# Transformer layer: attention values with queries on partitions, a ones column beside V, squares queued five steps on, six PSUM banks

## The chip, the cores and the metric

The kernel runs on the 8 cores of one Trainium2 chip, one batch element of 2048 rows on each, with no exchange between them. A time is in device microseconds and is that of the slowest core. Engines are named as in the profile: PE is TensorE (matmuls), PEld its weight loads, DVE VectorE, ACT ScalarE, POOL GpSimd and SP SyncE (these two only issue transfers here).

## The reference

```python
x = x + layernorm(attention(layernorm(x)))      # x: (8, 2048, 4096), 32 query heads, 8 KV heads, D = 128
x = x + layernorm(ffn(layernorm(x)))
# attention
q, k, v = split(x @ w_in.T)                     # then rotary embedding of q and k
probs = softmax(where(causal, q @ k.T / sqrt(128), -1e30))
out = (probs @ v) @ w_out.T
# ffn
routing = softmax(x @ gate_w.T)                 # 8 experts
in_scale, out_scale = routing @ in_channel_scale, routing @ out_channel_scale
out = (x * in_scale) @ sign(weight).T * out_scale + bias
```

## The kernel before, in words

Every engine has one queue, filled in the order in which the Python code calls `pe`, `act`, `dve` and `load`. An instruction that waits holds up all that stands behind it on its engine.

The backbone is `main()`: the projections and the FFN as one stream of 14336 matmuls of 512 columns, cut into 3584 steps of four. Steps 1 to 1536 are Q, K and V (`pass_qk`, `pass_c`) for two halves of the rows, steps 1537 to 2048 the first half of the output projection, to 2560 its second half, and the rest the FFN. A group of 32 matmuls (8 steps) fills a PSUM bank. Between steps, `Side` objects put in the work of the other stages, each spread evenly over a range of steps: attention of row blocks 0 and 1 over steps 802 to 1512 (beside Q, K and V of the second half), attention of blocks 2 and 3 over 1538 to 2040 (beside the output projection), layer norms 2 and 3 over 2058 to 3050, the final norm of the first half over 3092 to 3480. `at(n, f)` calls f at step n.

A row block `tb` has 512 queries. For each head, `attention` goes over key tiles of 128: `scores` multiplies K with Q into one of two banks (`RB`, by `next_s`), so keys lie on partitions and queries along the row; ACT takes the exponential into a tile `pt`; DVE masks the 128 columns on the diagonal with `tri`. Three tiles later (`LAG`) `values` multiplies V as weights with `pt` as the moving operand, adding up in one bank of `VB`. DVE adds all `pt` tiles of a head in `accf`; at the end of a head (`finish`) a matmul with `ones` sums `accb` over partitions, ACT copies the sums, DVE takes a reciprocal of 128x512 and multiplies the bank of values with it into `ast`, which SP stores to `As`.

In `pass_qk`, `rope` follows each group of 32 matmuls: DVE makes three products from the bank and adds them into `qst` or `k_sb`, and at once ACT squares that (`qsq`) and SP stores Q. The matmul with `ones` on the squares (`norm`) comes 13 steps later.

In `pass_c`, a pass of 128 matmuls (32 steps) takes four banks from `next_m` and goes over four chunks `c` of the contraction, in each over four row tiles `j`, so that the last quarter of the pass finishes one bank every 8 matmuls. In the FFN `out_scale` puts a small matmul (`ocs`) ahead of each of these last four, into a bank of `VB`, and ACT copies it to `osb`; `evac_f` multiplies the finished bank with `osb` (DVE `yt`), adds the bias, takes statistics, and stores `yst` or keeps `yk`. The bank is free after `yt`. ACT also turns each FFN weight tile into signs (`wsl<-wsl`), 15 steps after its load was issued.

Of the kernel before, what the change touches and what calls it, by code (L numbers as in the profile page):

```python
# [6 lines left out]
F32 = mybir.dt.float32  # L7
BF16 = mybir.dt.bfloat16
# [183 lines left out]
def build_program():  # L192
# [28 lines left out]
    R0, R1, R2 = BASE, BASE + 32 * K, BASE + 64 * K  # L221
    K0, V0, K1, V1 = (BASE + (96 + 16 * i) * K for i in range(4))
    W0 = BASE + 160 * K
    F0 = BASE + 192 * K
    al = nc.alloc_sbuf_tensor_at
# [75 lines left out]
    def next_m():  # L301
        turn["m"] += 1
        return MB[(turn["m"] - 1) % 4]

# [137 lines left out]
    def rope(b, tok, kind, h, tb):  # L442
# [19 lines left out]
        t_free[0] = [d]  # L462
        sq = act(f_act(qsq[n][:, :], dst, AF.Square), [d] + qsq_free[n])
        if kind == "q":
            q_tok[tb, h] = load("sync", Qs[tb, h], dst, f"qs{qs}", [d])
            qst_free[qs] = [q_tok[tb, h], sq]

        def norm():
            nbk = next_m()
            tk = pe(f_mm(nbk.f, ones[:, :], qsq[n][:, :]), [sq, c_one] + nbk.free, sig=True)  # L470
# [36 lines left out]
    def pass_c(g, kind, i, tb, c_inner):  # L507
# [30 lines left out]
    def evac_v(i, tb, j, b, tk):  # L538
        off = ((tb % 2) * 4 + j) * 1024 + i * 512
        ev = act(f_acopy(v_sb[tb // 2][:, off:off + 512], b.f), [tk] + kv_over[tb // 2])  # L540
        b.free = [ev]
        v_ready[tb // 2] = [ev]

# [58 lines left out]
    def attention(lo, hi):  # L602
# [4 lines left out]
        for k in range(lo, hi):  # L607
            tb, h = heads[k]
            diag = [3, 2, 1, 0] if tb else [0, 1, 2, 3]
            tiles = [(kc, 0) for kc in range(4 * tb)] + [(4 * tb + j, j) for j in diag]  # L610
            for n, (kc, j) in enumerate(tiles):
                items.append((k, tb, h, kc, j, n, n == len(tiles) - 1))
        state = {}
        accs = {}
        acc = {}

        def scores(it):
            k, tb, h, kc, j, n, last = it
            qn = k % 4
            if n == 0:  # L620
# [12 lines left out]
            b.free = [ex]  # L633
            if kc >= 4 * tb:
                ex = dve(f_tt(pt[s][:, c0:c0 + 128], pt[s][:, c0:c0 + 128], tri[:, :], ALU.mult),
                         [ex, tc[1]])

            pa = state[n - 1, k][0] if n else None
            u = None
            ab = accb[k % 2]  # L640
            if n == 1:
                if c0:
                    dve(f_vcopy(accf[:, 0:c0], pt[pa][:, 0:c0]), [ex] + accf_free[0])
                u = dve(f_tt(accf[:, c0:512], pt[pa][:, c0:512], pt[s][:, c0:512], ALU.add),
                        [ex] + accf_free[0])
                state[0, k][2] = u
            elif n and not last:
                u = dve(f_tt(accf[:, c0:512], accf[:, c0:512], pt[s][:, c0:512], ALU.add), [ex, acc[k]])
            elif last:
                if c0:  # L650
                    dve(f_vcopy(ab[:, 0:c0], accf[:, 0:c0]), [acc[k]] + accb_free[k % 2])
                u = dve(f_tt(ab[:, c0:512], accf[:, c0:512], pt[s][:, c0:512], ALU.add),
                        [ex, acc[k]] + accb_free[k % 2])
                accf_free[0] = [u]
            acc[k] = u
            state[n, k] = [s, ex, u]

        def values(it):
            k, tb, h, kc, j, n, last = it
            s, ex, u = state[n, k]  # L660
            c0 = j * 128
            vb = VB[k % 2]
            vo = (kc % 8) * 1024 + (h // 4) * 128
            w = [ex] + v_ready[kc // 8]
            if n == 0:
                w = w + vb.free
            tk = pe(f_mm(vb.f[:, c0:512], v_sb[kc // 8][:, vo:vo + 128], pt[s][:, c0:512],
                         n == 0, last), w, sig=True)
            pt_free[s] = [tk, u]
            if last:  # L670
                finish(k, tb, h, tk, vb, u)

        def finish(k, tb, h, tk, vb, u):
            m = k % 2
            b = next_s()
            xs = pe(f_mm(b.f, ones[:, :], accb[m][:, :]), [u] + b.free, sig=True)
            accb_free[m] = [xs]
            ln = act(f_acopy(sums[m][:, :], b.f), [xs] + rec_free[m])
            b.free = [ln]
# [3 lines left out]
            vb.free = [nv]  # L683
            rec_free[m] = [nv]
            st = load("sync", As[tb, :, h * 512:(h + 1) * 512], ast[n][:, :], f"as{n}", [nv])
            ast_free[n] = [st]
            as_tok[tb] = latest(as_tok.get(tb, []), [st])

        for n in range(len(items) + LAG):
            if n < len(items):  # L690
                scores(items[n])
            if n >= LAG:
                values(items[n - LAG])
            yield 0.3 + (512 - items[min(n, len(items) - 1)][4] * 128) / 512

    def att_total(tbs):
        return sum(32 * ((4 * tb) * 1.3 + 4 * 0.3 + 2.5) for tb in tbs) + LAG

# [150 lines left out]
    osb_tok = {}  # L849
    osb_free = [[], []]  # L850
    yst_free = [[] for _ in yst]
# [11 lines left out]
    def out_scale(i, tb, j):  # L863
# [120 lines left out]
    for s in range(4):  # L984
        w_load(0, s, [loaded[0][3]] if s else [])
    load_tables(0, [])
    load_tables(1, [])
# [28 lines left out]
    def ln1_b4():  # L1016
# [27 lines left out]
    def after_attention():  # L1044
# [4 lines left out]
        load_consts()  # L1049

    def o2_gone():
        o2_over[0] = latest(*[o2_free["b", n] for n in range(len(o2b))])
        osb_free[0] = osb_free[1] = bia_free[0] = o2_over[0]
        for n in range(len(yst)):
            yst_free[n] = o2_over[0]
# [118 lines left out]
```

How the kernel before makes its waits and increments, by code:

```python
        def f(e, make=make, tgt=tgt, pairs=tuple(pairs)):  # L122
            for (h, v) in pairs:
                e.wait_ge(h, v)
            i = make(e)
            if tgt is not None:
                i.then_inc(*tgt)
# [19 lines left out]
    def wait(self, eng, toks):  # L147
        pairs = tuple((self.sem[t[0]][0], t[1]) for t in toks)
        self.q[eng].append(lambda e, pairs=pairs: [e.wait_ge(h, v) for (h, v) in pairs])
```

## Time and profile before

| | |
|---|---|
| median of 3 runs | 4518.11 us (4515.8 to 4521.88) |
| the profiled execution | 4516.76 us |
| span of its slowest core, core 0 | 4515.0 us (others from 4483.6) |
| PE busy | 3961.6 us, 88% |
| DVE busy | 2708.6 us, 60% |
| ACT busy | 1585.4 us, 35% |
| granted TensorE clock, core 0 | 0.958 |

A page of the profile gives busy time by engine, the costliest groups of instructions with the idle time just before them and what ended it, and the chain of work that ended last. PE's busy time counts a matmul from start to its end in the array, and neighbours overlap; how fast a stream runs is read from the distance of starts. Names such as `ps<-blk_r,wsl` stand for out<-moving,weights, without buffer numbers.

### The profile page before, as it was taken

What the parts mean: (1) busy time and instruction counts of PE and PEld (TensorE: products, weight loads), DVE (VectorE), ACT (ScalarE), POOL (GpSimd) and SP (SyncE); (2) the same over time, 40 slices, a digit from 0 to 9 for tenths busy, and PEclk for the clock granted to TensorE, in tenths of its full rate; (3) what the DMA queues carried; (4) which work ended last, traced back from release to release, by engine and by line L of the source; (5) the groups of instructions that cost most, each with busy time, mean ns of one, the idle gap of its engine ahead of it and who ended that gap; (6) DMA issues with size and microseconds to landing.
All of it is one profiled execution on the core that took longest, in us unless ns stands there. A gap on an engine that the chain in (4) does not pass through costs nothing.

```text
span 4515.0 us, 58416 instructions; the slowest of 8 cores (4483.6 to 4515.0 us)
## 1 busy us (share of the span) xinstructions
PE 3961.6 (88%) x18992; PEld 1762.3 (39%) x18992; DVE 2708.6 (60%) x4130; ACT 1585.4 (35%) x2341; POOL 137.5 (3%) x263
## 2 busy tenths in 40 slices
PE   3999999877788889988889999999997889998994
PEld 2444444433334334433334444444443334343341
DVE  6504556778777676588888887334344556433325
ACT  1111111222233223466666665221233334343433
POOL 0000000000000000000000000000000000000001
PEclk7999999998999999999999999999998999999996
DMA  7445556533324324533333334876756566677769
GB/s 192 84 87 104 109 109 124 115 76 71 70 64 92 70 50 75 142 67 68 68 64 64 64 63 100 212 186 161 180 122 149 147 134 160 129 165 169 184 135 270
DMA packets 174967, 529.81 MB, mean 117 GB/s; under 512 B 19664, under 2 KB 94544, under 8 KB 141904
## 3 DMA queue, kind: packets, MB, share of 16 engines
q0 software_dynamic: 37296, 252.26, 32.7%
q1 hardware_dynamic: 137376, 273.80, 19.6%
q8 instruction: 161, 2.64, 0.2%
q14 instruction: 134, 1.10, 0.1%
HBM read 635.63 MB, written 125.83 MB: 169 GB/s over the span
## 4 chain that ended last, share of the span: by engine, by line
PE 48%; DVE 23%; DMA 16%; issue 8%; ACT 4%; SPq 1%; DVEq 1%; ACTq 0%; POOL 0%; POOLq 0%
PE ps L28 47%; DVE rec L68 6%; DVE accf L48 5%; DMA o<-out2s 4%; DMA out<-xfc 4%; DVE t L48 3%; ACT pt L36 3%; DVE bn L72 2%; DMA x<-xin 1%; DMA bia<-bias_in 1%; DMA wsl<-wffn 1%; PE ps L32 1%; DMA Qs<-qst 1%; DVE qst L48 1%; SPq L84 1%
## 5 line engine op out<-in xcount | busy, mean ns | idle before, releaser
L28 PE MATMUL ps<-wsl,blk_r 128*128 128x512 bf16 x7168 | 1692.1, 383 | 37.3 <-DVE yt L48 25.6
L28 PE MATMUL ps<-blk_r,wsl 128*128 128x512 bf16 x5120 | 1228.5, 389 | 5.1 <-DVE t L48 4.1
L28 PEld LDWEIGHTS ps<-wsl,blk_r 128*128 128x128 bf16 x7168 | 689.6, 98 | 857.0 <-issue 100.9
L36 ACT ACTIVATE pt<-ps,qmx 128x512 bf16<-128x512 f32 (+3 forms) x1280 | 758.1, 620 | 615.9 <-PE ps L28 550.8
L28 PEld LDWEIGHTS ps<-blk_r,wsl 128*128 128x128 bf16 x5120 | 509.0, 100 | 601.4 <-issue 62.1
L48 DVE TENSOR_TENSOR accf<-accf,pt 128x512 f32<-128x512 f32 (+3 forms) x896 | 533.9, 596 | 122.2 <-ACT pt L36 42.1
L28 PE MATMUL ps<-qb,k_sb 128*128 128x512 bf16 (+3 forms) x1280 | 448.3, 351 | 150.9 <-ACT pt L36 144.3
L28 PE MATMUL ps<-wsl,blk_kv 128*128 128x512 bf16 x2048 | 484.4, 387 | 41.4 <-DVE yt L48 40.3
L28 PE MATMUL ps<-pt,v_sb 128*128 128x512 bf16 (+3 forms) x1280 | 444.9, 352 | 72.1 <-DVE pt L48 72.1
L68 DVE RECIPROCAL rec<-sums 128x512 f32<-128x512 f32 x128 | 428.3, 3346 | 7.0 <-ACT sums L44 7.0
L36 ACT ACTIVATE qsq<-qst 128x512 bf16<-128x512 bf16 x128 | 80.5, 629 | 746.5 <-DVE qst L48 739.7
L36 ACT ACTIVATE wsl<-wsl 128x4096 bf16<-128x4096 bf16 x64 | 231.0, 3615 | 266.8 <-DMA wsl<-wffn 266.7
L28 PEld LDWEIGHTS ps<-wsl,blk_kv 128*128 128x128 bf16 x2048 | 190.4, 99 | 286.7 <-issue 91.8
L28 PEld LDWEIGHTS ps<-qb,k_sb 128*128 128x128 bf16 x1280 | 126.0, 98 | 336.2 <-issue 210.0
L48 DVE TENSOR_TENSOR t<-ps,cosb 128x512 f32<-128x512 f32 x160 | 110.0, 687 | 226.3 <-PE ps L28 226.0
L48 DVE TENSOR_TENSOR t<-ps,sinb 64x512 f32<-64x512 f32 x320 | 220.3, 688 | 10.0
L72 DVE BATCH_NORM_STATS2 bn<-o 128x6 f32<-128x512 bf16 x128 | 78.1, 679 | 233.9 <-DMA o<-out2s 233.9
L28 PEld LDWEIGHTS ps<-pt,v_sb 128*128 128x128 bf16 x1280 | 125.9, 98 | 229.4 <-issue 110.0
L48 DVE TENSOR_TENSOR yt<-ps,osb 128x512 f32<-128x512 f32 x128 | 86.9, 679 | 180.1 <-ACT osb L44 95.0
L72 DVE BATCH_NORM_STATS2 bn<-x 128x6 f32<-128x512 f32 x256 | 162.4, 682 | 47.8 <-DMA x<-xin 41.9
L48 DVE TENSOR_TENSOR pt<-pt,tri 128x128 bf16<-128x128 bf16 x512 | 112.5, 220 | 114.1 <-ACT pt L36 113.3
L44 ACT CAST osb<-ps 128x512 bf16<-128x512 f32 x128 | 73.6, 582 | 231.8 <-PE ps L28 120.0
(82 smaller groups left out, 2156.5 us busy)
## 6 DMA issues: line engine op xcount, KB each, us to landing
wsl<-wqk POOLq DMA_DIRECT2D x80, 1024.0 KB, 10.0
x<-xin SPq DMA_DIRECT2D x128, 512.0 KB, 9.2
wsl<-wout POOLq DMA_DIRECT2D x64, 1024.0 KB, 10.9
wsl<-wffn POOLq DMA_DIRECT2D x64, 1024.0 KB, 12.5
x2s<-x SPq DMA_DIRECT2D x64, 512.0 KB, 7.9
wsl<-wv POOLq DMA_DIRECT2D x16, 1024.0 KB, 10.6
Qs<-qst SPq DMA_DIRECT2D x128, 128.0 KB, 2.9
qb<-Qs SPq DMA_DIRECT2D x128, 128.0 KB, 2.3
```

Source lines behind the costliest of these rows:

```text
L28: return lambda e: e.matmul(out, lhsT, rhs, start=start, stop=stop)
L32: return lambda e: e.transpose(out, in_, ident)
L36: return lambda e: e.activation(out, in_, func, bias=bias, scale=scale)
L44: return lambda e: e.copy(out, in_)
L48: return lambda e: e.tensor_tensor(out, a, b, op=op)
L68: return lambda e: e.reciprocal(out, in_)
L72: return lambda e: e.bn_stats(out, in_)
L84: return lambda e: e.dma_start(out=out, in_=in_)
```

## The change

**Values.** `values` now takes 128-column pieces of `pt` as weights and moves V, so queries come to lie on partitions. V has a 129th column of ones beside each head's 128, and that column of the result is the sum of the probabilities. A full tile is four matmuls of 129 columns in place of one of 512; the four query pieces of a head share the two banks of `VB`, where before each head had one of them. `scaled` takes the reciprocal of two columns and multiplies, per bank; `turned` transposes the head's 128x512 result back with four matmuls, and DVE copies it to `ast`. `accf`, `accb`, the matmul with `ones` and ACT's copy of the sums are gone. The values of a head's first three tiles are issued together, two tiles later than before; diagonal tiles go in rising order in all blocks.

**Squares.** `square` (with the store of Q) is queued five steps after `rope`.

**Banks.** From step 2046 on `next_m` goes round six banks. `out_scale` uses `next_s`, comes at the third chunk (`c == 2`) and has four `osb`; `yst` has three buffers in place of five.

```diff
@@ -219,26 +219,29 @@
+    VN = 129
+    VBYTES = 8 * 8 * VN * 2
...
-    v_sb = [al(f"v_sb{i}", [128, 8 * 1024], BF16, offset=o) for i, o in enumerate((V0, V1))]
+    v_sb = [al(f"v_sb{i}", [128, 64 * VN], BF16, offset=o) for i, o in enumerate((V0, V1))]
...
-    pt = [al(f"pt{i}", [128, 512], BF16, offset=R1 + (4 + i) * K) for i in range(8)]
-    accf = al("accf", [128, 512], F32, offset=R1 + 12 * K)
-    accb = [al(f"accb{i}", [128, 512], BF16, offset=R1 + (14 + i) * K) for i in range(2)]
-    sums = [al(f"sums{i}", [128, 512], F32, offset=R1 + (16 + 2 * i) * K) for i in range(2)]
-    rec = [al(f"rec{i}", [128, 512], F32, offset=R1 + (20 + 2 * i) * K) for i in range(2)]
+    pt = [al(f"pt{i}", [128, 512], BF16, offset=R1 + (4 + i) * K) for i in range(10)]
+    an = [al(f"an{i}", [128, 512], BF16, offset=R1 + (14 + i) * K) for i in range(2)]
+    rec = [al(f"rec{i}", [128, 4], F32, offset=R1 + (16 + i) * K) for i in range(2)]
@@ -283,9 +286,9 @@
-    osb = [small(f"osb{i}", [128, 512], BF16, K) for i in range(2)]
+    osb = [small(f"osb{i}", [128, 512], BF16, K) for i in range(4)]
...
-    yst = [small(f"yst{i}", [128, 512], BF16, K) for i in range(5)]
+    yst = [small(f"yst{i}", [128, 512], BF16, K) for i in range(3)]
@@ -300,7 +303,7 @@
-        return MB[(turn["m"] - 1) % 4]
+        return MB[(turn["m"] - 1) % len(MB)]
@@ -460,14 +463,21 @@
-        sq = act(f_act(qsq[n][:, :], dst, AF.Square), [d] + qsq_free[n])
-        if kind == "q":
-            q_tok[tb, h] = load("sync", Qs[tb, h], dst, f"qs{qs}", [d])
-            qst_free[qs] = [q_tok[tb, h], sq]
+        due = []
+
+        def square():
+            if not due:
+                due.append(act(f_act(qsq[n][:, :], dst, AF.Square), [d] + qsq_free[n]))
+                if kind == "q":
+                    q_tok[tb, h] = load("sync", Qs[tb, h], dst, f"qs{qs}", [d])
+                    qst_free[qs] = [q_tok[tb, h], due[0]]
+
+        at(step[0] + 5, square)
 
         def norm():
+            square()
@@ -514,7 +524,7 @@
-            if kind == "f" and c == 3:
+            if kind == "f" and c == 2:
                 out_scale(i, tb, j)
@@ -536,10 +546,17 @@
+    def ones_in(half):
+        col = v_sb[half].ap().rearrange("p (a b) -> p a b", b=VN)[:, :, 128:129]
+        v_one[half] = [dve(f_set(col, 1.0), kv_over[half])]
@@ -606,18 +622,16 @@
-            diag = [3, 2, 1, 0] if tb else [0, 1, 2, 3]
...
+            for kc in range(4 * tb + 4):
+                items.append((k, tb, h, kc, max(0, kc - 4 * tb)))
@@ -631,70 +645,79 @@
...
-            elif n and not last:
-                u = dve(f_tt(accf[:, c0:512], accf[:, c0:512], pt[s][:, c0:512], ALU.add), [ex, acc[k]])
...
         def values(it):
...
-            tk = pe(f_mm(vb.f[:, c0:512], v_sb[kc // 8][:, vo:vo + 128], pt[s][:, c0:512],
-                         n == 0, last), w, sig=True)
...
+            for n in list(range(j + 1, 4)) + [j]:
+                vb = VB[n // 2]
...
+                if n == j:
+                    w = w + [mk]
+                tk = pe(f_mm(vb.f[:, (n % 2) * VN:(n % 2 + 1) * VN], pt[s][:, n * 128:(n + 1) * 128], v,
+                             first, n % 2 == 1 and kc == 4 * tb + n), w, sig=(n == j))
+            pt_free[s] = [tk]
+            if kc - 4 * tb in (1, 3):
+                scaled(k, (kc - 4 * tb) // 2, tk)
+
+        def scaled(k, m, tk):
...
+            rc = dve(f_rcp(rc3, v3[:, :, 128:129]), [tk] + rec_free[k % 2])
+            nv = dve(f_tt(an[k % 2][:, m * 256:(m + 1) * 256].rearrange("p (a b) -> p a b", b=128),
+                          v3[:, :, 0:128], rc3.broadcast_to([128, 2, 128]), ALU.mult),
+                     [tk, rc] + an_free[k % 2])
+            vb.free = [nv]
+            norm[k] = nv
+
+        def turned(k):
+            tb, h = heads[k]
             b = next_s()
-            xs = pe(f_mm(b.f, ones[:, :], accb[m][:, :]), [u] + b.free, sig=True)
...
-            ln = act(f_acopy(sums[m][:, :], b.f), [xs] + rec_free[m])
...
-            rc = dve(f_rcp(rec[m][:, :], sums[m][:, :]), [ln])
+            for n in range(4):
+                tk = pe(f_tr(b.h[:, n * 128:(n + 1) * 128], an[k % 2][:, n * 128:(n + 1) * 128], ident[:, :]),
+                        ([norm[k]] + b.free) if n == 0 else (), sig=(n == 3))
...
-            nv = dve(f_tt(ast[n][:, :], vb.f, rec[m][:, :], ALU.mult), [tk, rc] + ast_free[n])
...
+            ev = dve(f_vcopy(ast[n][:, :], b.h[:, 0:512]), [tk] + ast_free[n])
+            b.free = [ev]
...
+        for n, it in enumerate(items):
+            k, tb, h, kc, j = it
+            at_n = n + LAG + max(0, 2 - kc)
+            todo.setdefault(at_n, []).append(lambda it=it: values(it))
+            if kc == 4 * tb + 3:
+                todo.setdefault(at_n + 3, []).append(lambda k=k: turned(k))
@@ -865,9 +888,9 @@
-        n = fin["os"] % 2
+        n = fin["os"] % 4
         fin["os"] += 1
-        b = VB[n]
+        b = next_s()
@@ -1048,9 +1073,14 @@
+    def more_banks():
+        MB.extend(VB)
...
+    at(2046, more_banks)
```

Where a square stands on ACT: the exponentials (`pt`) around two squares of the first attention half, of before and then of the change.

```order
L36 ACTIVATE pt_66<-ps,qmx 128x512
L44 COPY sums_76<-ps 128x512
L36 ACTIVATE pt_67<-ps,qmx 128x512
L36 ACTIVATE qsq_128<-qst_124 128x512
L36 ACTIVATE pt_68<-ps,qmx 128x128
```

```order
L36 ACTIVATE pt_66<-ps,qmx 128x512
L36 ACTIVATE pt_67<-ps,qmx 128x384
L36 ACTIVATE qsq_127<-qst_123 128x512
L36 ACTIVATE pt_68<-ps,qmx 128x256
L36 ACTIVATE pt_69<-ps,qmx 128x128
```

The square still stands among the exponentials, now five steps behind the `rope` whose result it reads (that one is on DVE), and the copy of the sums is gone.

The seam of two heads on PE in the second attention half (`wsl,blk_r` is the backbone, `qb,k_sb` scores, `ident,an` the transposes), before:

```order
L28 MATMUL ps<-pt_66,v_sb_51 128x384
L28 MATMUL ps<-wsl_54,blk_r_43 128x512 x4
L28 MATMUL ps<-qb_61,k_sb_48 128x512
L28 MATMUL ps<-pt_67,v_sb_51 128x512
L28 MATMUL ps<-accb_73,ones 128x512
L28 MATMUL ps<-wsl_54,blk_r_43 128x512 x4
```

and after:

```order
L28 MATMUL ps<-qb_61,k_sb_48 128x512
L28 MATMUL ps<-v_sb_51,pt_71 128x129
L28 MATMUL ps<-qb_61,k_sb_48 128x512
L28 MATMUL ps<-wsl_54,blk_r_43 128x512 x4
L28 MATMUL ps<-qb_61,k_sb_48 128x512 x2
L32 MATMUL ps<-ident,an_74 128x128 x4
L28 MATMUL ps<-v_sb_50,pt_72 128x129 x4
L28 MATMUL ps<-v_sb_50,pt_73 128x129 x4
L28 MATMUL ps<-v_sb_50,pt_64 128x129 x4
```

Two or three scores now follow each other without values between them, then the four transposes and the twelve value matmuls of three tiles.

The last quarters of an FFN pass on PE, before:

```order
L28 MATMUL ps<-wsl_54,blk_kv_47 128x512 x32
L28 MATMUL ps<-ocs,rt_90 128x512
L28 MATMUL ps<-wsl_55,blk_kv_47 128x512 x8
L28 MATMUL ps<-ocs,rt_90 128x512
L28 MATMUL ps<-wsl_55,blk_kv_47 128x512 x8
```

and after:

```order
L28 MATMUL ps<-ocs,rt_89 128x512
L28 MATMUL ps<-wsl_54,blk_kv_47 128x512 x8
L28 MATMUL ps<-ocs,rt_89 128x512
L28 MATMUL ps<-wsl_54,blk_kv_47 128x512 x8
L28 MATMUL ps<-ocs,rt_89 128x512
```

The `ocs` matmuls moved from the fourth chunk (`wsl` 55) to the third (`wsl` 54), 32 backbone matmuls earlier.

## Rows read from the trace of the kernel before

**Rows 1.** Windows by stage: length, busy us (instructions) per engine, PEclk, DMA share, GB/s.

```profile
180.00:689.00 509.00, 503.87 (x2423) 231.70 (x2422) 217.92 (x322) 60.65 (x94) 18.48 (x35) 1.00 0.54 100
850.00:1747.00 897.00, 729.83 (x3261) 323.67 (x3260) 673.40 (x1076) 256.78 (x472) 21.27 (x40) 0.93 0.35 74
1747.00:1872.00 125.00, 124.96 (x598) 57.68 (x596) 57.60 (x89) 42.04 (x77) 4.22 (x8) 1.00 0.47 98
1872.00:2802.00 930.00, 824.46 (x3869) 363.61 (x3868) 802.81 (x1214) 603.94 (x1019) 16.37 (x31) 1.00 0.34 72
```

**Rows 2.** Timeline in the first attention half: start us, length us, instruction, [idle before].

```profile
1200.20 3.35 DVE L68 RECIPROCAL rec<-sums 128x512 f32<-128x512 f32 x1
...
1208.01 0.63 ACT L36 ACTIVATE qsq<-qst 128x512 bf16<-128x512 bf16 x1 [7.50 <-DVE qst L48]
...
1209.36 0.58 PE L28 MATMUL ps<-qb,k_sb 128*128 128x512 bf16 x1 [3.00 <-ACT pt L36]
```

**Rows 3.** Forms on PE, 850:1747: count, busy us, mean ns, idle before and releaser.

```profile
L28 PE MATMUL ps<-qb,k_sb 128*128 128x512 bf16 x163 | 64.7, 397 | 23.9 <-ACT pt L36 20.6 <-DMA qb<-Qs 3.1
...
L28 PE MATMUL ps<-accb,ones 128*128 128x512 bf16 x57 | 23.6, 413 | 32.1 <-ACT pt L36 31.9
...
L28 PE MATMUL ps<-qb,k_sb 128*128 128x384 bf16 x58 | 20.2, 348 | 52.1 <-ACT pt L36 52.1
...
L28 PE MATMUL ps<-qb,k_sb 128*128 128x256 bf16 x58 | 16.6, 287 | 31.0 <-ACT pt L36 31.0
...
L28 PE MATMUL ps<-qb,k_sb 128*128 128x128 bf16 x58 | 13.2, 228 | 22.4 <-ACT pt L36 22.4
```

**Rows 4.** Forms on ACT, 850:1747, same columns.

```profile
L36 ACT ACTIVATE qsq<-qst 128x512 bf16<-128x512 bf16 x61 | 38.4, 629 | 323.2 <-DVE qst L48 323.2
```

**Rows 5.** Forms on PE, 1872:2802, same columns.

```profile
L28 PE MATMUL ps<-qb,k_sb 128*128 128x512 bf16 x704 | 265.3, 379 | 14.7 <-ACT pt L36 13.7
...
L28 PE MATMUL ps<-pt,v_sb 128*128 128x512 bf16 x704 | 261.9, 379 | 0.0
...
L28 PE MATMUL ps<-accb,ones 128*128 128x512 bf16 x64 | 24.2, 378 | 12.0 <-ACT pt L36 11.5 <-DVE accb L48 0.5
...
L28 PE MATMUL ps<-pt,v_sb 128*128 128x128 bf16 x64 | 13.8, 216 | 72.1 <-DVE pt L48 72.1
```

**Rows 6.** Timeline of PE around 842 us.

```profile
841.41 1.89 PE L28 MATMUL ps<-blk_r,wsl 128*128 128x512 bf16 x8
843.14 0.61 PE L32 MATMUL ps<-ident,xl 128*128 128x128 bf16 x8
843.59 1.68 PE L28 MATMUL ps<-blk_r,wsl 128*128 128x512 bf16 x7
```

**Rows 7.** Timeline of PE around 3450 us.

```profile
3450.80 0.95 PE L28 MATMUL ps<-gate,blk_r 128*128 128x8 bf16 x32
```

**Rows 8.** The page, costliest groups of the whole run.

```profile
L28 PEld LDWEIGHTS ps<-pt,v_sb 128*128 128x128 bf16 x1280 | 125.9, 98 | 229.4 <-issue 110.0
...
L48 DVE TENSOR_TENSOR accf<-accf,pt 128x512 f32<-128x512 f32 (+3 forms) x896 | 533.9, 596 | 122.2 <-ACT pt L36 42.1
...
L68 DVE RECIPROCAL rec<-sums 128x512 f32<-128x512 f32 x128 | 428.3, 3346 | 7.0 <-ACT sums L44 7.0
...
L48 DVE TENSOR_TENSOR t<-ps,sinb 64x512 f32<-64x512 f32 x320 | 220.3, 688 | 10.0
...
L48 DVE TENSOR_TENSOR pt<-pt,tri 128x128 bf16<-128x128 bf16 x512 | 112.5, 220 | 114.1 <-ACT pt L36 113.3
```

**Rows 9.** Waits of the whole run: us in total, times, longest.

```profile
PE ps L28 <- DVE yt L48: 65.9, 20, 18.2
...
PE ps L28 <- ACT osb L44: 47.0, 9, 9.3
```

**Rows 10.** Tile yst: landing of its stores.

```profile
DMA to landing us min/median/max: 1.9/2.7/22.8
```

**Rows 11.** The page, DMA issues: count, KB each, median us to landing.

```profile
Qs<-qst SPq DMA_DIRECT2D x128, 128.0 KB, 2.9
```

More of the change, by code:

```diff
@@ L221, in build_program @@
     R0, R1, R2 = BASE, BASE + 32 * K, BASE + 64 * K
-    K0, V0, K1, V1 = (BASE + (96 + 16 * i) * K for i in range(4))
-    W0 = BASE + 160 * K
-    F0 = BASE + 192 * K
+    VN = 129
+    VBYTES = 8 * 8 * VN * 2
+    K0 = BASE + 96 * K
+    V0 = K0 + 16 * K
+    K1 = V0 + VBYTES
+    V1 = K1 + 16 * K
+    W0 = V1 + VBYTES
+    F0 = W0 + 32 * K
     al = nc.alloc_sbuf_tensor_at
@@ L462, in rope @@
         t_free[0] = [d]
-        sq = act(f_act(qsq[n][:, :], dst, AF.Square), [d] + qsq_free[n])
-        if kind == "q":
-            q_tok[tb, h] = load("sync", Qs[tb, h], dst, f"qs{qs}", [d])
-            qst_free[qs] = [q_tok[tb, h], sq]
+        due = []
[6 more added lines that the diff above has]
+        at(step[0] + 5, square)
         def norm():
+            square()
             nbk = next_m()
-            tk = pe(f_mm(nbk.f, ones[:, :], qsq[n][:, :]), [sq, c_one] + nbk.free, sig=True)
+            tk = pe(f_mm(nbk.f, ones[:, :], qsq[n][:, :]), [due[0], c_one] + nbk.free, sig=True)
             qsq_free[n] = [tk]
@@ L608, in attention @@
             tb, h = heads[k]
-            diag = [3, 2, 1, 0] if tb else [0, 1, 2, 3]
[L610 to L615, printed above, removed]
+            for kc in range(4 * tb + 4):
+                items.append((k, tb, h, kc, max(0, kc - 4 * tb)))
+        todo = {}
+        made = {}
+        norm = {}
         def scores(it):
-            k, tb, h, kc, j, n, last = it
+            k, tb, h, kc, j = it
             qn = k % 4
-            if n == 0:
+            if kc == 0:
                 q_load(k + 3)
@@ L673, in finish @@
-        def finish(k, tb, h, tk, vb, u):
-            m = k % 2
-            b = next_s()
-            xs = pe(f_mm(b.f, ones[:, :], accb[m][:, :]), [u] + b.free, sig=True)
-            accb_free[m] = [xs]
-            ln = act(f_acopy(sums[m][:, :], b.f), [xs] + rec_free[m])
-            b.free = [ln]
-            rc = dve(f_rcp(rec[m][:, :], sums[m][:, :]), [ln])
+            made[k, kc] = (s, ex, mk)
+        def values(it):
+            k, tb, h, kc, j = it
+            s, ex, mk = made.pop((k, kc))
+            vo = ((kc % 8) * 8 + h // 4) * VN
+            v = v_sb[kc // 8][:, vo:vo + VN]
+            tk = None
+            opened = set()
+            for n in list(range(j + 1, 4)) + [j]:
+                vb = VB[n // 2]
+                first = kc == 0 and n // 2 not in opened
+                opened.add(n // 2)
+                w = [ex] + v_ready[kc // 8]
+                if kc == 0:
+                    w = w + vb.free
+                if n == j:
[5 more added lines that the diff above has]
+                scaled(k, (kc - 4 * tb) // 2, tk)
@@ L681, in finish @@
+        def turned(k):
+            tb, h = heads[k]
+            b = next_s()
+            tk = None
+            for n in range(4):
+                tk = pe(f_tr(b.h[:, n * 128:(n + 1) * 128], an[k % 2][:, n * 128:(n + 1) * 128], ident[:, :]),
+                        ([norm[k]] + b.free) if n == 0 else (), sig=(n == 3))
+            an_free[k % 2] = [tk]
+            rec_free[k % 2] = [norm[k]]
             n = k % 3
-            nv = dve(f_tt(ast[n][:, :], vb.f, rec[m][:, :], ALU.mult), [tk, rc] + ast_free[n])
@@ L683, in finish @@
-            vb.free = [nv]
-            rec_free[m] = [nv]
-            st = load("sync", As[tb, :, h * 512:(h + 1) * 512], ast[n][:, :], f"as{n}", [nv])
+            ev = dve(f_vcopy(ast[n][:, :], b.h[:, 0:512]), [tk] + ast_free[n])
+            b.free = [ev]
+            st = load("sync", As[tb, :, h * 512:(h + 1) * 512], ast[n][:, :], f"as{n}", [ev])
             ast_free[n] = [st]
             as_tok[tb] = latest(as_tok.get(tb, []), [st])
-        for n in range(len(items) + LAG):
+        for n, it in enumerate(items):
+            k, tb, h, kc, j = it
+            at_n = n + LAG + max(0, 2 - kc)
+            todo.setdefault(at_n, []).append(lambda it=it: values(it))
+            if kc == 4 * tb + 3:
+                todo.setdefault(at_n + 3, []).append(lambda k=k: turned(k))
@@ L690, in attention @@
+        n = 0
+        while n < len(items) or todo:
             if n < len(items):
                 scores(items[n])
-            if n >= LAG:
-                values(items[n - LAG])
+            for f in todo.pop(n, ()):
+                f()
             yield 0.3 + (512 - items[min(n, len(items) - 1)][4] * 128) / 512
+            n += 1
     def att_total(tbs):
-        return sum(32 * ((4 * tb) * 1.3 + 4 * 0.3 + 2.5) for tb in tbs) + LAG
+        return sum(32 * ((4 * tb) * 1.3 + 4 * 0.3 + 2.5) for tb in tbs) + 6
@@ L849, in build_program @@
     osb_tok = {}
-    osb_free = [[], []]
+    osb_free = [[] for _ in osb]
     yst_free = [[] for _ in yst]
@@ L985, in build_program @@
         w_load(0, s, [loaded[0][3]] if s else [])
+    ones_in(0)
     load_tables(0, [])
@@ L1026, in ln1_b4 @@
         kv_over[1] = p.now("sT", "sV")
+        ones_in(1)
     LN1 = 10
@@ L1049, in after_attention @@
         load_consts()
+    def more_banks():
+        MB.extend(VB)
     def o2_gone():
         o2_over[0] = latest(*[o2_free["b", n] for n in range(len(o2b))])
-        osb_free[0] = osb_free[1] = bia_free[0] = o2_over[0]
+        bia_free[0] = o2_over[0]
+        for n in range(len(osb)):
+            osb_free[n] = o2_over[0]
         for n in range(len(yst)):
```

45 lines of the change are left out of this document (11 added, 34 removed).

## The prediction

> **What bounds the kernel now.** I first cut the run into its stages with the view of windows, and asked in each how much of PE's time is matmuls that start as early as they can. In a stream at the full clock eight matmuls of 512 columns start 1.73 us before what follows them, 216 ns each, and eight transposes of 128 columns, each with weights of its own, take 0.45 us, 56 ns each [rows 6]; 384 and 256 columns in proportion are 162 and 109 ns. That gives each stage a floor.
>
> In the first attention half (850 to 1747 us) PE starts 3261 matmuls [rows 1]. Scores of the three narrow widths are 58 each [rows 3] and values as many, 348. The other 2913 at 0.216 make 629.2 us, the narrow ones 116 × (0.162 + 0.109 + 0.056) = 37.9. The floor is 667 us of 897, so **230 us are lost**. In the second half (1872 to 2802) it is 3869 − 6 × 64 = 3485 wide ones, 752.8 us, and 128 × (0.162 + 0.109 + 0.056) = 41.9, together 795 of 930: **135 us lost**. Beside them stand two stages that lose next to nothing: Q without attention, where PE is busy 503.9 of 509 us, and the last of V with attention, 124.96 of 125 [rows 1]. So neither `rope` nor attention alone holds PE up, but the two together, and attention at its denser rate in the second half.
>
> What ends the waits differs. In the first half they are scores and sums that wait for ACT: 20.6 + 31.9 + 52.1 + 31.0 + 22.4 = 158 us [rows 3]; the granted clock is 0.93 there [rows 1], so a seventh of the time ran at 1.2 GHz, half of 126 us, 63 us lost, after such waits. ACT itself is busy only 257 us, and stands idle 323 us ahead of 61 squares, 5.3 us each, waiting for DVE's sum of `rope` [rows 4]. The timeline shows the chain in one place: a reciprocal holds DVE 3.35 us, `rope` comes late behind it, the square keeps ACT idle 7.5 us with exponentials queued behind it, and PE's next scores find no bank for 3.0 us [rows 2]. In the second half no squares exist; there 72 us are values of a diagonal tile that wait for DVE's mask, and 27 us scattered waits, nearly all for ACT [rows 5]. DVE is busy 803 of 930 us [rows 1] with additions of 596 ns and reciprocals of 3346 ns [rows 8], and the mask stands behind them.
>
> **The change, part by part.**
>
> *Values on PE.* A head in block tb has 16 tb + 10 pieces of 128 queries, over 32 heads of four blocks 4352 in place of 1280 matmuls, each with weights of its own. What is 512 wide becomes four of 129. Nothing of this shape runs in the kernel before; the nearest row below is the transposes at 56 ns [rows 6], above it would be a weight load that doesn't hide, 98 ns by itself [rows 8], after which the matmul runs, 98 + 56 = 154 ns. I take 56: the transposes also load 128x128 weights each time, and 32 gate matmuls of 8 columns, with a 128x128 load each, take 0.95 us together, 30 ns apiece [rows 7], so a load hides in less. Then a full tile costs 224 in place of 216 ns, a 384 one 168 for 162, a 256 one 112 for 109. First half: 163 × 8 + 58 × (6 + 3) ns = 1.8 us, and four transposes per head in place of one `ones` matmul, 57 × 8 ns = 0.5; second half 704 × 8 + 64 × (6 + 3 + 8) = 6.7 us. In all **+9 us** on PE.
>
> The Trainium skill, page "TensorE: Matmul & The Clock Gate", section "Back-to-back issue gap", speaks against this: a stream of load and matmul pairs at 128 columns goes at about 81 ns a matmul there. The trace's 56 ns disagree [rows 6]. By the page 4352 × 25 ns = 109 us come on top, and the sum below would be 4320, an estimate.
>
> *DVE and ACT.* Additions, large reciprocals and the last product go. In come per head two small reciprocals, two products of 256 columns and one copy; between the mask's 220 ns and the 690 of a 512-column operation I take 0.4 us each, 2 us a head. In the second half DVE keeps its 256 masks (56 us) and gains 64 × 2 = 128: 184 us in place of 803. Even at 0.69 us each it stays under 280. So the masks are on time, and a masked piece is now the last matmul of its tile. ACT's copies of the sums leave too; even with all of its 604 us [rows 1] in a stage of 850 ACT has room, so PE becomes the bound there.
>
> *Squares.* Five steps are 20 matmuls, 4.3 us, and with the attention between them 667/612 = 1.09 us a step, 5.4 us. `rope` is four operations of 0.69 us [rows 8], some 3 us from the end of its group; without reciprocals and additions ahead of it DVE should be at most 1.5 us behind. The sum is there when ACT comes to the square. Cover for the move: the `norm` matmul comes 13 steps after `rope`, so 8 remain for a square of 0.63 us. The store of Q moves with it on SP: its buffer is written again 16 steps on, 11 steps or 12 us remain for a landing of 2.9 us [rows 11]; what stands behind on SP are loads of Q three heads ahead.
>
> *What stays lost.* First half: nothing as the lower end is 10 us (1 to 2%, as Q without attention); upper end 100, if `rope` still delays masks, the two `VB` banks or the transposes. I take 30, nearer the stages that lose nothing. Second half: at a seam of heads two or three scores follow each other with no values between; an instruction on ACT takes 0.59 us on average [rows 1], the two `RB` banks are then both full, and the transposes wait for one. I put 0.7 us to each of 64 heads, with a little for copies on ACT 50 us; ends 15 and 95 (the waits not ended by masks were 63).
>
> So 850 to 1747 becomes 667 + 2 + 30 = 699, **−198 us**; 1872 to 2802 becomes 795 + 7 + 50 = 852, **−78 us**.
>
> *Six banks.* With four, a bank of the FFN must be free 24 matmuls, 5.2 us, after its last; with six the next pass starts on two others and the slack grows by 16 matmuls, 3.5 us. PE waits 20 times for `yt`, 65.9 us, longest 18.2 [rows 9]. If only the longest kept its rest of 14.7 us, 51 would go; if nothing, 0. Most are short, a few long ones come from DVE waiting for a load and keep their rest: **−30 us**. Of the 47 us that `ocs` waits for ACT [rows 9] I count nothing: `ocs` still has two banks, now shared with the layer norms. Three `yst` could make DVE wait for a store; the median landing of 2.7 us [rows 10] is covered by the 5.2 us between a buffer's uses, the longest, 22.8, is not. For this part I keep −80 to +20.
>
> The ones column is two DVE fills far ahead of use; V's evacuation writes the same elements.
>
> **Sum.** 4516.8 (profiled execution; the median shown is 1.3 higher) − 198 − 78 − 30 = **4211 us**.
>
> **Rivals.** *Weight loads set the pace* at 98 ns: 4352 × 42 = 183 us more, 4394. For it: one load per 129 columns; against it the transposes and the gate. Chance 0.05. *Loads don't hide at all*, because `pt` as weights arrives just in time: 154 ns, 4352 × 98 = 426 us more, 4637, **slower than before**. It decides from 56 + 306/4352 = 126 ns a matmul. Chance 0.03. *The square still waits*: DVE is late for other reasons (`rope`, masks and the new products) and half of the first half's gain is missing: 4310. For it: DVE still has 3.4 us of `rope` and `norm` every 8 steps. Chance 0.10. *Seams cost more*, 1 us on each of the 121 heads counted, since one set of `VB` banks serves all heads and must be emptied by DVE before the next head's values: 4332. Against it: three tiles lie between. Chance 0.08. *More comes back*: the lower ends, 20 + 35 + 35 us: 4121. Chance 0.05. The forecast, with 4160 to 4270 of its own, keeps 0.69.
>
> **The numbers.** The range 4120 to 4335 takes in the forecast, the late square and the seams, and leaves out 0.08 above and what of the lower case lies under 4120. About 0.2%, 9 us, is what a measurement can tell here; all cases but one lie far below, so faster is 0.95, same 0.01, slower 0.04.
>
> **What would show it.** Right: squares no longer have idle time ahead of them on ACT; the granted clock of the first half goes to about 1; no wait of values for masks; DVE under 300 us in the second half; four value matmuls start within 0.23 us. Wrong: value matmuls over 80 ns apart, or scores that wait for ACT or DVE at each seam for over 1.5 us, or `yst` waiting for stores. Stages: 700, 850, and the FFN some 30 us shorter.

## The result, and the profile after

The changed kernel is faster: ratio to the kernel before **0.9273, 95% interval 0.9246 to 0.9300**. Two executions took 4186.63 and 4193.31 us; the first is the profiled one, whose rows follow, those of its slowest core 3 where nothing else is said. The forecast was 4211 us. In other executions, whatever the kernel, some cores show a lower granted clock and run longer: ratios leave these out, and the rows of e1, e2 and e10 come from a core that kept its clock in the stages shown.

| stage (backbone steps) | before | forecast | after |
|---|---|---|---|
| Q without attention (80 to 640) | 509 | 509 | 517 |
| first attention half (802 to 1414) | 897 | 699 | 676 |
| second attention half (1538 to 2040) | 930 | 852 | 855 |
| all the rest of the profiled execution | 2181 | 2151 | 2139 |
| profiled execution | 4516.8 | 4211 | 4186.6 |

The stages of before are those of [rows 1]; those of after are the windows below, cut at the same backbone steps. The row of the rest is what is left of the profiled execution. Its forecast holds the −30 us of the six banks.

The page, changed kernel: span, and busy time with share and instructions of each engine.

```profile
span 4184.8 us, 61634 instructions; the slowest of 8 cores (4163.6 to 4184.8 us)
...
PE 3895.5 (93%) x22448; PEld 1901.6 (45%) x22448; DVE 1736.6 (41%) x3300; ACT 1524.4 (36%) x2213; POOL 137.1 (3%) x263
```

The windows of the changed kernel, columns as in [rows 1]: Q without attention, first half, second half.

```profile
180.00:697.00 517.00, 506.37 (x2425) 232.82 (x2424) 218.01 (x322) 61.07 (x94) 18.47 (x35) 0.99 0.51 99
854.00:1530.00 676.00, 671.91 (x4089) 347.88 (x4088) 386.74 (x908) 237.13 (x418) 21.11 (x40) 0.99 0.46 97
1656.00:2511.00 855.00, 824.96 (x6360) 472.37 (x6359) 160.34 (x576) 567.72 (x956) 15.85 (x30) 1.00 0.34 78
```

Read them against [rows 1] in three columns. PE: the first half leaves 4 us of 676 without a matmul, where it was 167 of 897; the second 30 of 855, where it was 106 of 930. DVE: 387 in place of 673, and 160 in place of 803 us. Granted clock: 0.99 in the first half, where it was 0.93. In the clock's own records of the kernel before it stands at its lower level, 1.2 GHz, in 29 pieces of this window, 123 us in all, and ahead of each of them PE had waited; in the changed kernel there is one such piece, 6.8 us, which begins 3 us into a wait of 4.1 us for a square. At half the clock the difference is worth up to 58 of the 221 us by which the half got shorter, an estimate.

The forms on ACT and DVE in the first half (columns as in [rows 3]): the squares of [rows 4], and what took the place of the large reciprocals and additions of [rows 8].

```profile
L36 ACT ACTIVATE qsq<-qst 128x512 bf16<-128x512 bf16 x61 | 38.0, 622 | 5.3 <-DVE qst L48 4.8
```

```profile
L48 DVE TENSOR_TENSOR an<-ps,rec 128x256 bf16<-128x256 f32 x115 | 48.9, 425 | 12.5 <-DVE rec L68 0.7
...
L60 DVE COPY ast<-ps 128x512 bf16<-128x512 bf16 x57 | 24.1, 423 | 0.0
...
L68 DVE RECIPROCAL rec<-ps 128x2 f32<-128x2 f32 x115 | 18.9, 164 | 29.2 <-PE ps L28 29.2
```

Ahead of 61 squares ACT now stands idle 5.3 us in all, 323 before. A head costs DVE two reciprocals of 164 ns, two products of 425 and one copy of 423, 1.6 us.

The forms on PE in the second half, to be held against [rows 5].

```profile
L28 PE MATMUL ps<-v_sb,pt 128*128 128x129 bf16 x3200 | 301.5, 220 | 0.0
...
L28 PE MATMUL ps<-qb,k_sb 128*128 128x512 bf16 x704 | 259.2, 379 | 9.7 <-ACT pt L36 9.0
...
L32 PE MATMUL ps<-ident,an 128*128 128x128 bf16 x256 | 24.5, 217 | 17.6 <-ACT pt L36 16.9 <-DVE an L48 0.5
```

No value matmul waits any more; the 72 us for masks are gone. What waits most is the first transpose of a head, 17.6 us in 64 heads, then scores, and what ends the transposes' waits is ACT's `pt`, not the product `an` that they read: it is the bank that is late. The masks on DVE in the second half, before and then after, show why the values no longer wait for them:

```profile
L48 DVE TENSOR_TENSOR pt<-pt,tri 128x128 bf16<-128x128 bf16 x256 | 56.2, 219 | 0.0
```

```profile
L48 DVE TENSOR_TENSOR pt<-pt,tri 128x128 bf16<-128x128 bf16 x256 | 57.8, 226 | 476.2 <-ACT pt L36 471.5 <-issue 0.4
```

Before, DVE came to every mask straight from other work; now it stands idle until the exponential is there. The order of the diagonal tiles and the place of the masked piece in its tile changed too, and no run takes these apart from the lighter DVE.

The timeline of one seam of heads shows the late bank.

```profile
2209.45 2.62 ACT L36 ACTIVATE pt<-ps,qmx 128x512 bf16<-128x512 f32 x4 [0.51 <-PE ps L28]
...
2210.32 0.38 PE L28 MATMUL ps<-qb,k_sb 128*128 128x512 bf16 x1
...
2210.86 0.38 PE L28 MATMUL ps<-qb,k_sb 128*128 128x512 bf16 x1 [0.16 <-ACT pt L36]
...
2211.63 0.38 PE L32 MATMUL ps<-ident,an 128*128 128x128 bf16 x4 [0.40 <-ACT pt L36]
2211.85 0.85 PE L28 MATMUL ps<-v_sb,pt 128*128 128x129 bf16 x12
```

The scores and the transposes share the two `RB` banks, and both are still being read by exponentials.

The price of a full tile, in the timeline: a run of four value matmuls between two scores.

```profile
2203.85 0.38 PE L28 MATMUL ps<-qb,k_sb 128*128 128x512 bf16 x1
2204.07 0.39 PE L28 MATMUL ps<-v_sb,pt 128*128 128x129 bf16 x4
2204.29 0.33 PE L28 MATMUL ps<-qb,k_sb 128*128 128x384 bf16 x1
```

The four start at 2204.07 and what follows them at 2204.29: 0.22 us, about 55 ns each.

The waits of the whole run that answer to [rows 9], and one that grew: us in total, times, longest.

```profile
PE ps L28 <- DVE yt L48: 29.9, 4, 10.1
...
PE ps L32 <- DVE o L52: 25.0, 6, 7.8
...
PE ps L28 <- ACT osb L44: 43.2, 6, 31.6
```

The waits for `yt` fall from 65.9 us in 20 to 29.9 in 4. The waits of the layer norms' transposes for DVE (`o`) are 25.0. The waits for `osb` are about as long as before, but one of them, 31.6 us in the last pass, makes up most; the stage in which it lies (from step 3480 on) takes 177 us on this core, 183 before. There ACT and DVE wait for loads of `xtc`; that these set the stage's pace is a reading, which no run tests.

### The profile page after: what moved, and what is told of

Its sections match the earlier page's. It is cut to its first block, busy times and chain, and to the rows that moved or that the text cites. A ratio compares the mean times of both kernels' runs of the same rounds, so it can differ in the third digit from the quotient of the medians.

```text
span 4184.8 us, 61634 instructions; the slowest of 8 cores (4163.6 to 4184.8 us)
## 1 busy us (share of the span) xinstructions
PE 3895.5 (93%) x22448; PEld 1901.6 (45%) x22448; DVE 1736.6 (41%) x3300; ACT 1524.4 (36%) x2213; POOL 137.1 (3%) x263
## 4 chain that ended last, share of the span: by engine, by line
PE 76%; DMA 12%; DVE 6%; issue 3%; ACT 3%; SPq 1%; DVEq 0%; ACTq 0%; POOLq 0%; POOL 0%
PE ps L28 74%; DMA out<-xfc 3%; DMA o<-out2s 3%; PE ps L32 2%; DVE bn L72 2%; DMA x<-xin 2%; ACT pt L36 1%; DMA xtc<-x2s 1%; DMA ys<-yst 1%; DMA out<-xtc 1%; DMA Qs<-qst 1%; DVE yt L48 1%; DVE t L48 1%; SPq L84 1%; DVE yst L48 1%
## 5 line engine op out<-in xcount | busy, mean ns | idle before, releaser
L28 PE MATMUL ps<-blk_r,wsl 128*128 128x512 bf16 x5120 | 1186.7, 380 | 6.0 <-DVE t L48 3.2
L28 PEld LDWEIGHTS ps<-wsl,blk_r 128*128 128x128 bf16 x7168 | 673.1, 98 | 742.1 <-issue 58.1
L28 PEld LDWEIGHTS ps<-blk_r,wsl 128*128 128x128 bf16 x5120 | 490.5, 98 | 554.1 <-issue 13.9
L28 PE MATMUL ps<-qb,k_sb 128*128 128x512 bf16 (+3 forms) x1280 | 436.7, 347 | 12.5 <-ACT pt L36 11.8
L28 PE MATMUL ps<-v_sb,pt 128*128 128x129 bf16 x4352 | 409.1, 220 | 0.0
L28 PEld LDWEIGHTS ps<-v_sb,pt 128*128 128x128 bf16 x4352 | 316.6, 98 | 134.5 <-issue 0.6
L36 ACT ACTIVATE mv<-mv,epsc 128x1 f32<-128x1 f32 x64 | 18.9, 295 | 401.2 <-DVE mv L76 401.1
L64 DVE TENSOR_REDUCE qmx<-ps 128x1 f32<-128x512 f32 x128 | 88.3, 690 | 106.8 <-PE ps L28 106.7
```

What stands on the lines that cost most here:

```text
L28: return lambda e: e.matmul(out, lhsT, rhs, start=start, stop=stop)
L36: return lambda e: e.activation(out, in_, func, bias=bias, scale=scale)
L64: return lambda e: e.reduce_max(out, in_, axis=AX.X, negate=negate)
```

## The experiments

Each kernel is the one before or the changed one with an edit, of which the lines that matter are shown (`...` stands for the others). Ratios are to the kernel before, run beside it on the same chip.

**e1: the squares alone.** The kernel before with `square` queued five steps on, and nothing else of the change.

```diff
-        sq = act(f_act(qsq[n][:, :], dst, AF.Square), [d] + qsq_free[n])
...
+        at(step[0] + 5, square)
```

> The kernel before, with only the square and the store of Q queued five steps after rope. If the square's place on ACT is what makes PE wait in the first attention half, that half (897 us from step 802 to step 1414) falls to about 720 and the run to about 4340. If what counts is DVE's load (reciprocals and additions ahead of rope and the masks), which stays here, the square goes on waiting or the values wait for masks, the half keeps over 830 us and the run stays over 4450. The second attention half (929 us) and the FFN should not move in either case.

Ratio 0.9658 (0.9626 to 0.9691). The window of the first half, and two forms in it.

```profile
850.00:1599.00 749.00, 691.26 (x3255) 315.49 (x3253) 661.18 (x1072) 264.32 (x470) 21.27 (x40) 0.98 0.42 88
```

```profile
L36 ACT ACTIVATE qsq<-qst 128x512 bf16<-128x512 bf16 x61 | 38.4, 629 | 92.9 <-DVE qst L48 92.7
...
L28 PE MATMUL ps<-pt,v_sb 128*128 128x128 bf16 x58 | 12.7, 218 | 32.7 <-DVE pt L48 32.7
```

The first half goes from 897 to 749 us, −148, between the two cases of the expectation. The squares still keep ACT idle for 93 us, because DVE with its additions and large reciprocals is later than five steps, and masked tiles now wait for DVE as they did in the second half of the kernel before.

**e2: the values alone, square in its old place.** The changed kernel with the square right behind `rope`.

```diff
-        at(step[0] + 5, square)
+        square()
```

> The changed kernel with the square and the store of Q put back directly behind rope. If the square's place counts, the first attention half goes from 676 us to over 780 and the run to over 4290. If the unloaded DVE alone does it, rope's sum comes some 3 us after its group, ACT waits 3 us at most, the half stays under 710 and the run under 4225. The 5 to 8 us that Q without attention lost with the change should come back (509 against 517 us).

Ratio 0.9436 (0.9396 to 0.9477). The window of the first half, and forms on ACT and PE in it.

```profile
843.00:1582.00 739.00, 680.68 (x4090) 344.84 (x4089) 391.31 (x908) 229.96 (x418) 21.11 (x40) 1.00 0.44 90
```

```profile
L36 ACT ACTIVATE qsq<-qst 128x512 bf16<-128x512 bf16 x61 | 38.4, 629 | 219.2 <-DVE qst L48 199.2 <-DVE rec L68 20.0
...
L28 PE MATMUL ps<-qb,k_sb 128*128 128x512 bf16 x165 | 63.0, 382 | 21.8 <-ACT pt L36 18.6 <-DMA qb<-Qs 3.1
...
L32 PE MATMUL ps<-ident,an 128*128 128x128 bf16 x228 | 22.0, 219 | 15.6 <-ACT pt L36 15.4 <-DVE pt L48 0.3
```

739 us, −158. DVE is busy only 391 of them, and ACT still stands idle 219 us ahead of squares: with a light DVE it is the square's place in the queue that costs, since ACT comes to it while `rope` is being computed. Each part alone takes off 148 and 158 us, both together 221: 85 us of the lost time could be had by either.

**e3: the FFN part alone.** The kernel before with six banks, `out_scale` at the third chunk, four `osb`, three `yst`.

```diff
...
-            if kind == "f" and c == 3:
+            if kind == "f" and c == 2:
...
+    def more_banks():
+        MB.extend(VB)
...
```

> The kernel before, with only the FFN's part: six banks from step 2046, out_scale at the third chunk with four osb in the banks of next_s, three yst. If this part is worth what the stages after step 2058 gained in the changed kernel (some 40 us), the run is about 4478 to 4488; if those gains came from another arrival of loads and stores after a shorter attention, it stays within 10 us of 4518. The two attention halves should not move.

Ratio 0.9949 (0.9920 to 0.9978): 23 us less, between 10 and 36, again between the two cases of the expectation. The two attention halves don't move. Two waits of the whole run.

```profile
PE ps L28 <- DVE yt L48: 31.9, 4, 12.7
...
PE ps L32 <- DVE o L52: 23.9, 6, 8.6
```

Both are close to the changed kernel's 29.9 and 25.0, so they come from this part; in the kernel before, PE waited 65.9 us for `yt` and 10.3 us ahead of the transposes that read `o`.

**e4: each value matmul twice.** Sums and values are both doubled by it, so their quotient is the same; PE does 4352 more matmuls.

```diff
-                tk = pe(f_mm(vb.f[:, (n % 2) * VN:(n % 2 + 1) * VN], pt[s][:, n * 128:(n + 1) * 128], v,
-                             first, n % 2 == 1 and kc == 4 * tb + n), w, sig=(n == j))
...
+                pe(f_mm(out, piece, v, first, False), w)
+                tk = pe(f_mm(out, piece, v, False, n % 2 == 1 and kc == 4 * tb + n), (), sig=(n == j))
```

> The changed kernel with every value matmul issued twice, so that sums and values are both doubled and their ratio stays: 4352 more matmuls of 129 columns, each with a weight load. If PE is the bound in both attention halves and such a matmul costs 56 ns, the run grows by 244 us to about 4432. At 81 ns it would grow by 352 to 4540. If ACT or the latency of scores and exponentials bounds the second half, part of it hides and the growth stays under 200.

Ratio 0.9768 (0.9739 to 0.9796). The windows of both halves, and the timeline at a full tile.

```profile
854.00:1585.00 731.00, 727.14 (x5082) 404.28 (x5081) 387.54 (x908) 237.01 (x418) 21.10 (x40) 1.00 0.43 90
1719.00:2736.00 1017.00, 996.12 (x9565) 655.17 (x9564) 160.97 (x576) 584.54 (x956) 15.84 (x30) 1.00 0.29 66
```

```profile
2200.34 0.62 PE L28 MATMUL ps<-v_sb,pt 128*128 128x129 bf16 x8
2200.79 1.03 PE L28 MATMUL ps<-wsl,blk_r 128*128 128x512 bf16 x4
```

Each has a weight load of its own (5081 and 9564 on PEld, the second count of each window). In the first half 5082 − 4089 = 993 more matmuls take 731 − 676 = 55 us more, 55 ns each; in the timeline eight take 0.45 us, 56 ns each. In the second half 3205 more take 162 us, 51 ns each, where 56 would make 179: of the missing 17 us 9 were time without a matmul (30 us in the changed kernel, 21 here), the rest is not placed. With the 9 us that the stage between the halves grows by, 126 to 135, that makes 226. A load that set the pace at 98 ns would have cost 4352 × 98 = 426 us; the ratio rose by 0.0495, 224 us.

**e5: the store of Q right behind `rope`.** The changed kernel, its square left five steps on.

```diff
+        if kind == "q":
+            q_tok[tb, h] = load("sync", Qs[tb, h], dst, f"qs{qs}", [d])
...
-                    q_tok[tb, h] = load("sync", Qs[tb, h], dst, f"qs{qs}", [d])
```

> The changed kernel with the store of Q queued directly behind rope again, the square alone five steps later. If the 7 to 10 us that Q without attention lost with the change come from the store, queued on SP behind other transfers so that DVE's next sum finds its buffer still being read, steps 80 to 802 go from 674 to about 664 and the run falls by as much. If they come from the square's new place among ACT's copies, nothing moves. The first attention half stays at 676 either way, unless the store had a part in it.

Ratio 0.9338 (0.9318 to 0.9359). It was aimed at the stage of Q without attention, where the changed kernel has one long wait, which its timeline shows passing from DVE to ACT to PE.

```profile
415.26 0.69 DVE L48 TENSOR_TENSOR qst<-t,t 128x512 bf16<-128x512 f32 x1 [14.39 <-DMA Qs<-qst]
416.05 0.63 ACT L36 ACTIVATE qsq<-qst 128x512 bf16<-128x512 bf16 x1 [17.24 <-DVE qst L48]
...
416.82 0.59 PE L28 MATMUL ps<-qsq,ones 128*128 128x512 bf16 x1 [6.82 <-ACT qsq L36]
```

With the early store DVE's waits for it in that stage are 9.2 us in 2, the longest 8.5, much like the 10.2 us in 2 of the kernel before, and the stage is back at 508 to 509 us on every core (from the first matmul of step 80 to that of step 640; cores whose records have all 14336 backbone matmuls, here and below). In the changed kernel it takes 510 to 517. But the first half is 678 to 681 us, not 676, so the store has a part in it, and the whole is not better. Why the first half gets longer is open.

**e6: values ahead of the transposes at a seam.** The twelve value matmuls that stand behind the four transposes in the seam above go ahead of them; by then the exponentials have emptied a bank.

```diff
...
-                todo.setdefault(at_n + 3, []).append(lambda k=k: turned(k))
+                late.setdefault(at_n + 3, []).append(lambda k=k: turned(k))
...
-            for f in todo.pop(n, ()):
+            for f in todo.pop(n, []) + late.pop(n, []):
```

> The changed kernel with the twelve value matmuls of the seam issued ahead of the four transposes, 0.67 us later for these. If PE's wait at the seam is for the bank that the transposes need, the 24 us ahead of the transposes in the second attention half go and it falls from 855 to about 833. If ACT's pace over the three scores in a row is the limit, the wait moves to the next scores and the half stays over 848.

Ratio 0.9264 (0.9248 to 0.9281). The window of the second half, and the transposes in it.

```profile
1656.00:2491.00 835.00, 821.04 (x6359) 476.46 (x6358) 159.84 (x576) 567.74 (x956) 15.84 (x30) 1.00 0.35 80
```

```profile
L32 PE MATMUL ps<-ident,an 128*128 128x128 bf16 x256 | 24.7, 219 | 0.8 <-DVE an L48 0.5
```

The transposes' waits go from 17.6 to 0.8 us and the second half from 855 to 835, on every core. The first half stays at 676.

**e7: the changed kernel with four banks.**

```diff
-    at(2046, more_banks)
```

> The changed kernel with four banks to the end; out_scale at the third chunk, four osb and three yst stay. If the two more banks gave the gain behind step 2040, the run grows by 20 to 25 us; if the earlier out_scale and the four osb gave it, by less than 8.

Ratio 0.9335 (0.9320 to 0.9350). One wait of the whole run, and one form on PE.

```profile
PE ps L28 <- DVE yt L48: 62.0, 19, 17.6
```

```profile
L32 PE MATMUL ps<-ident,o 128*128 128x128 bf16 x512 | 40.7, 224 | 7.8 <-DVE o L52 7.6
```

The waits for `yt` are back (65.9 in the kernel before), and those of the transposes for `o` are down to 7.8 from 25.0. So on these cores the six banks save PE 32 us at one place and cost it 17 at the other: PE runs ahead of DVE where it was held back, and meets it again at the next layer norm.

Over all eight cores the balance is smaller still. Mean waits of PE from step 2058 on, e7 against the changed kernel: for `yt` 52 and 27 us, for `o2b` (ACT's copies of the output projection) 9 and 0, but for `o` 7 and 23 and for the signs `wsl` less than 1 and 9; 33 us saved, 25 lost. The stages agree: from step 2058 to the end e7 takes 1662 us (median of the cores), the kernels with six banks 1654 (the changed kernel), 1668 (e9) and 1647 (e6 and e8). e7 lies among them, so neither of the two cases of the expectation is shown. The kernel before takes 1682 and e3 1656.

**e8: e5 and e6 together.**

```diff
+        if kind == "q":
+            q_tok[tb, h] = load("sync", Qs[tb, h], dst, f"qs{qs}", [d])
...
+                late.setdefault(at_n + 3, []).append(lambda k=k: turned(k))
...
```

> The changed kernel with the store at once and the values ahead of the transposes. If both waits are as above and do not share time, the run falls by some 30 us to about 4160; if neither is, it stays at 4190.

Ratio 0.9263 (0.9246 to 0.9280), that of e6: Q without attention 508 us and the second half 835, as in each alone, but the first half again 681.

**e9: the changed kernel once more.**

> The changed kernel as it is, once more, for the size of differences of a few us between its variants: 4186 us, within 10; the second attention half 855 on every core, the stages behind step 2040 apart by 10 us and more between cores.

Ratio 0.9312 (0.9286 to 0.9337), executions of 4194 to 4210 us, all but one outside the expected 10 us around 4186. The two attention halves are the same to 1 us as in the first run (675.8 and 855.3 on the slowest core). What lies behind step 2058 differs from core to core within one execution, by 16 us in the first run, 23 here, 36 in e6 and 56 in e5, and the time is that of the slowest core: totals that differ by less than some 20 us don't tell two of these kernels apart, the two halves do.

**e10: e6 with a lead for layer norms 2 and 3.** The first statistics on a row tile come some seven steps later behind its load. Beside the lines of e6:

```diff
...
         st = None
+        yield 8
         for k in range(8):
             st = dve(f_bst(bn[:, bo + k * 6:bo + k * 6 + 6], o5[:, k * 512:(k + 1) * 512]), [od])
...
```

> The changed kernel with the values ahead of the transposes, and with layer norms 2 and 3 waiting eight units of their schedule (some seven steps) longer between the load of a row tile and DVE's first statistics on it, the rest of them packed denser. If what PE still loses from step 2058 to 3050 comes from DVE standing at these loads with the FFN's products behind it, DVE's 218 us of waiting for them fall below 120 and these stages (508 and 597 us, median core) lose 15 to 30 us together, the run about 4145 to 4160. If those losses come from the weights' transfers or from ACT, nothing moves, and the denser rest costs up to 10 us.

Ratio 0.9243 (0.9219 to 0.9268), beside e9 on one chip. DVE's waits for the loads of `o` are 164 us in 10 on core 0, 217 in 14 on that core in the changed kernel: they fall, but not below 120. From step 2058 to the end cores 0, 1 and 3 take 1642 to 1659 us (median 1649), no less than e6 without the lead (1647). PE's waits for `yt` did fall, to 1 to 15 us on cores 0 to 3 where e6 has 15 to 48, but those for `osb` are 45 to 60 us where e6 has 38 to 45: what the lead saves PE at one place it loses at the other. What e10 gains on e9 is in the main the 20 us of the seam; e9 is also long behind step 2058.

## Why the prediction was right

**The price of a value matmul (forecast 56 ns).** Right. e4 measures 55 ns in the first half, each matmul with its own load. The rivals at 98 and 154 ns, and the sum by the 81 ns of the Trainium skill, page "TensorE: Matmul & The Clock Gate", section "Back-to-back issue gap" (4320 us), fall with it: that section's 81 ns do not hold for this stream.

**First half (forecast 699, measured 676).** The mechanism was right and the residual too large: the floor and the new work were 669 us, and I added 30 for waits that might stay; 7 stayed, under the lower bound of 10. The bounds were 10 and 100, and "nearer the stages that lose nothing" should have been said with their own number: Q without attention loses 1%, which would be 7 us here. That squares and values both had to change is shown by e1 and e2: neither alone gets below 739. The square that still waits at its new place was a rival with 0.10; it is what e1 is, and needs a busy DVE.

**Second half (forecast 852, measured 855).** Right in sum: the masks' 72 us are gone, and DVE's load is down from 803 to 160 us (I had put 184); that the load is the cause is read from the masks' rows above and not tested apart. Of the 53 us above the floor of 802, 30 are time without a matmul in the window. The seam cost less than I put to it: 0.7 us a head, 45 us, against 17.6 of waits at the transposes, 20 us in the stage by e6. The other 23 us are spread over 6360 matmuls, 3.6 ns each, and belong to no wait that the trace names.

**Six banks (forecast −30).** Near in size, but by luck as far as the reason goes. The forecast counted what the waits for `yt` lose, and they do lose it, 36 us by the rows. It put nothing for waits that come back: the layer norms' transposes for DVE (`o`) and the matmuls for ACT's signs (`wsl`), 25 us by the means of e7 and the changed kernel. The whole part is worth 23 us (10 to 36) in e3. But e7, which has four banks, is also 20 us shorter behind step 2058 than the kernel before (1662 against 1682), within the spread of those with six; its ratio lies 10 us above e9, with intervals that overlap, and 28 above the first run. So what two more banks are worth by themselves is not shown, not even the sign, and what else gives the 20 us (the earlier `out_scale`, four `osb`, or other arrivals of loads) is open. Three `yst` made DVE wait little: 15.9 us in 5.

**Where the 24 us between forecast and result lie.** −23 in the first half, +3 in the second, and −4 in all the rest, in which Q without attention is 8 us longer on this core (1 to 8 on the others): the store of Q, queued later on SP, had once not landed when DVE came to its buffer. I had covered that with 12 us and a median landing of 2.9. The 12 us are 11 steps at the pace of the first half; in this stage a step takes 0.92 us, so 10 us remained, and the kernel before, with its 16 steps, already had two such waits, 10.2 us. The median landing is now 4.6, and the one wait was 14.4. e5 shows that the later store does it, and that taking it back gains nothing.

**Two smaller things in the working.** The lower ends were summed as 20 + 35 + 35, but the lower end of the six banks was −80, 50 under the forecast: 4106 and not 4121. And 9 us as what a measurement can tell was too little: the first run and e9, the same kernel, lie 18 us apart.

**What a next version would take.** Of all edits to the changed kernel only e6's gain is shown by its stage, 20 us, the same in e6, e8 and e10. Their ratios of 0.9243 to 0.9264 lie below the 0.9273 and 0.9312 of the changed kernel; the intervals of e6 and of e9 don't overlap, while that of the first run takes e6 in.

## What to carry to other kernels

Where an in-order engine waits for another, ask whether the waiting instruction could stand later in its queue, and price that apart from making the other engine faster: here each alone won two thirds of what both won together, because both shorten the same wait. A stage's floor from the distance of matmul starts forecast both halves to within 4%; the guessed remainder was the error, and it is better taken from the share that the best stages of the same kernel lose. When a buffer rule is relaxed, look for the next places at which the freed engine meets those that it waited for, and subtract the waits there: here they took back 25 of 33 us.

## What the runs showed of the hardware

A weight load of 128x128 for each 129-column matmul costs nothing here that shows beyond the columns: 129/512 of the 216 ns of a 512-column matmul are 54, and e4 measures 55. Yet a load by itself shows longer than the distance of two matmuls (the page of the changed kernel, its costliest groups):

```profile
L28 PE MATMUL ps<-v_sb,pt 128*128 128x129 bf16 x4352 | 409.1, 220 | 0.0
...
L28 PEld LDWEIGHTS ps<-v_sb,pt 128*128 128x128 bf16 x4352 | 316.6, 98 | 134.5 <-issue 0.6
```

Loads of 98 ns mean length cover 316.6 us in 4352, 73 ns each, so they overlap one another. DVE's reciprocal grows with its columns: 164 ns for two, 3346 for 512 [rows 8]. And eight cores with the same program and no exchange lie 16 to 56 us apart behind step 2058 (first run, e9, e6, e5), which sets how small a gain the time of the slowest core can show.
